# Four layers on eight cores: a first attention rebuilt with row-tiled scores and softmax sums taken on ScalarE, and a row-tiled Sinkhorn

### What is the reference?

```python
x = x + tanh(g_xattn[0]) * cross_attention(layernorm(x), ctx, Wq, Wkv, Wout, mask)    # 16 heads of 16, 120 context rows
x = x + tanh(g_ffn[0]) * ffn(layernorm(x))         # 256 -> 1024 -> 256, weights rounded to 8 bits, LoRA of rank 16
x = x + tanh(g_xattn[1]) * cross_attention(layernorm(x), ctx, Wq, Wkv)                # one head of 256
x = x + tanh(g_ffn[1]) * experts(layernorm(x))     # 16 experts, 256 -> 1024 -> 256, each takes 32 of 256 tokens

# the weights' rounding: scale = max|W| / 127; Wq = round(W / scale) * scale
# the router:
t = (x @ gate_query.T) / exp(log_temp)
for _ in range(6):
    t = t - logsumexp(t, over tokens); t = t - logsumexp(t, over experts)
gates, idx = top_k(exp(t), 32)
```

### Which lines change?

- First attention: four score pairs in place of eight chunks. Each pair is two matmuls with 64 rows each, placed in the upper and lower half of the array, over half as wide a key tile. The softmax sums come from the accumulator of each exponential instead of products with ones; a small reciprocal on DVE is spread over 16 columns for each head, transposed by PE and copied by ACT. Seven copies of transposed probabilities are on DVE and one (chunk 3) on ACT. The projection of each token tile is issued as soon as its two halves are there.
- The greatest absolute value of the second feed-forward matrix, its step size and its rounding move behind the first attention; the output bias enters as a PE product with a scaled row in place of two DVE operations.
- Second attention: centring moves from the query weights (ACT) to the product M1 (DVE); the scaled rstd and the scaling of the inverse sums are gone, and maxima and sums are kept in PSUM.
- Sinkhorn: logits, kernel and scale vector stand twice, 32 rows apart, and the two token tiles are two matmuls in different row groups and banks.
- POOL splits expert weights in portions of 2, 3, 3 and 24 halves in place of 6, 3 and 23. Small inputs are merged into one transfer, and the ffn weights' load waits for x.

```diff
+        SB = ((0, 1), (6, 7))
+        COPY_ACT = (3,)
+        RB = (4, 5, 0, 6)
...
+            sp.wait_ge(ld_x, 16)
             ld(wfc[:, 0:FF], ffn_w[:, 0:FF], ld_fc)
             ld(wfc[:, FF:], ffn_w[:, FF:KT * FF], ld_fc)
-            ld(lora_a, lora_a_w, ld_lora)
-            ld(lora_b[0:R], lora_b_w, ld_lora)
-            ld(small[:, :], small_w, ld_small)
-            ld(scal[:, :], scalars_in.rearrange("(a d) -> a d", a=1).broadcast_to([P, 5]), ld_small)
+            ld(rest[:, :], rest_w, ld_rest)
+            ld(lora_b[0:R], lora_b_w[:, 0:FF], ld_lora_b)
+            ld(bias_row[0:1], lora_b_w[0:1, FF:], ld_lora_b)
+            ld(attn1, attn1_w, ld_attn1)
             ld(wpj, ffn_w[:, KT * FF:], ld_pj)
-            ld(b_pj, b_pj_w, ld_bpj)
-            ld(attn1, attn1_w, ld_attn1)
-            ld(bpb[:, :], b_proj_in.rearrange("(a d) -> a d", a=1).broadcast_to([P, D]), ld_small)
-            ld(b2[0:E], b2_in, ld_small)
+            ld(b2[0:E], b2_in, ld_b2)
...
-            def scores(c):
-                g, n = c // 2, c % 2
-                pe.wait_ge(q_ready, g // 2 + 1)
-                pe.wait_ge(kbd_ready, g // 2 + 1)
-                if c >= 3:
-                    pe.wait_ge(s_masked, 4 * (c - 2))
-                pe.matmul(bank(SB[c % 3], 4 * C), qT[:, g // 2, n * P:n * P + P], kbd[:, g // 2, g % 2::2, :],
-                                  start=True, stop=True).then_inc(s_mm, 1)
+            def scores(p):
+
+                n, m = p // KT, p % KT
+                pe.wait_ge(q_ready, KT)
+                pe.wait_ge(kbd_ready, m + 1)
+                if p >= 2:
+                    pe.wait_ge(s_masked, 2 * HC * (p - 1))
+                for r in range(2):
+                    q = slice(64 * r, 64 * r + 64)
+                    pe.matmul(bank(SB[p % 2][r], HC * C), qT[q, m, n * P:n * P + P], kbd[q, m], start=True, stop=True,
+                              tile_position=(64 * r, 0)).then_inc(s_mm, 1)
 
...
-            def weighted(g):
-
-                m, odd = g // 2, g % 2
-                if g == 2:
+            def weighted(p):
+
+                n, m = p // KT, p % KT
+                if p == 0:
+                    pe.wait_ge(v0_ready, 1)
+                if p == 1:
                     pe.wait_ge(step_size, 1)
-                if g == 0:
-                    pe.wait_ge(v0_ready, 1)
-                    pe.wait_ge(consts, CONSTS_LATER)
-                probs_copied(pe, 2 * g)
-                probs_copied(pe, 2 * g + 1)
-                for den in range(2):
-                    for i, hd in enumerate(heads(g)):
-                        w = half_ones[0:C, odd, :] if den else Vpad[0:C, hd, :]
-                        last = pe.matmul(bank(4 + m)[32 * i:32 * i + 32, den * S:den * S + S], w, PT[0:C, g % 2, i, :],
-                                         start=(odd == 0 and den == 0), stop=(odd == 1 and den == 1),
-                                         tile_position=(0, 32 * i))
+                if p >= 2:
+                    pe.wait_ge(att_ready, p - 1)
+                probs_copied(pe, 2 * p)
+                probs_copied(pe, 2 * p + 1)
+                for odd in range(2):
+                    for j in range(4):
+                        hd = 2 * j + odd
+                        last = pe.matmul(bank(4 + m)[STRIP * j:STRIP * j + STRIP, n * P:n * P + P], Vpad[0:C, HM * m + hd, :],
+                                         PT[0:C, (2 * p + hd // HC) % 4, hd % HC, :], start=(odd == 0), stop=(odd == 1),
+                                         tile_position=(0, STRIP * j))
                 last.then_inc(pv_mm, 1)
+
+            def inverse_spread(p):
+
+                pe.wait_ge(wide_ready, p + 1)
+                pe.transpose(bank(RB[p])[:, 3 * P:], wide[:, p % 2, :], ident[:, :]).then_inc(rT_mm, 1)
+
+            def projected(n):
+
+                for m in range(KT):
+                    pe.wait_ge(att_ready, KT * n + m + 1)
+                    last = pe.matmul(bank(1 + 6 * n)[:, 0:D], attT[:, m, n * P:n * P + P], wout0T[:, m, :],
+                                     start=(m == 0), stop=(m == KT - 1))
+                last.then_inc(wo_mm, 1)
...
             for c in range(CHUNKS):
-                if c + 3 < CHUNKS:
-                    scores(c + 3)
+                if c in (1, 3):
+                    scores(2 + c // 2)
                 transposed(c)
+                if c == 2:
+                    weighted(0)
+                    inverse_spread(0)
+                    pe.wait_ge(ones_set, 1)
+                    pe_maxima_as_rows(pe, 0, 5)
                 if c == 4:
                     pe_maximum_spread(pe, 0, 5)
...
-            weighted(HG - 1)
-            pe_maxima_as_rows(pe, 1, 7)
-            pe_maximum_spread(pe, 1, 7)
-            pe.wait_ge(ld_attn1, 16)
-            for m in range(KT):
-                for n in range(NT):
-                    pe.wait_ge(att_ready, 1 if m == 0 else 2 + n)
-                    last = pe.matmul(bank(6 - 6 * n)[:, 0:D], attT[:, m, n * P:n * P + P], wout0T[:, m, :],
-                                     start=(m == 0), stop=(m == KT - 1))
-                    if m == KT - 1:
-                        last.then_inc(wo_mm, 1)
-
-
-            pe.wait_ge(step_size, 4)
-            project(7, 0, wk1, ctxT, C).then_inc(k1_mm, 1)
+                    weighted(1)
+                    inverse_spread(1)
+                if c == 6:
+                    pe.wait_ge(ld_attn1, 16)
+                    inverse_spread(2)
+                    weighted(2)
+                    projected(0)
+            inverse_spread(3)
+            weighted(3)
+            projected(1)
+
+            project(2, 0, wk1, ctxT, C).then_inc(k1_mm, 1)
...
+            def inverse(p):
+
+                n, m = p // KT, p % KT
+                dve.wait_ge(s_exp, 2 * HC * (p + 1))
+                dve.reciprocal(rsum[:, n, HM * m:HM * m + HM], esum[:, n, HM * m:HM * m + HM]).then_inc(rsum_ready, 1)
+                dve.wait_ge(rsum_ready, p + 1)
+                if p >= 2:
+                    dve.wait_ge(rT_mm, p - 1)
+                dve.tensor_copy(wide[:, p % 2, :].rearrange("p (h a) -> p h a", a=A),
+                                rsum[:, n, HM * m:HM * m + HM].unsqueeze(2).broadcast_to([P, HM, A])).then_inc(wide_ready, 1)
+
+            def normalised(p):
+
+                n, m = p // KT, p % KT
+                dve.wait_ge(pv_mm, p + 1)
+                dve.wait_ge(rT_ready, p + 1)
+                dve.tensor_tensor(attT[:, m, n * P:n * P + P], bank(4 + m)[:, n * P:n * P + P], rT[:, m, n * P:n * P + P],
+                                  ALU.mult).then_inc(att_ready, 1)
+
...
+            for c in range(CHUNKS):
+                if c + 2 < CHUNKS:
+                    masked(c + 2)
+                if c % 2 == 1:
+                    inverse(c // 2)
+                if c not in COPY_ACT:
+                    copied(c)
+                if c in (0, 1):
                     dve.wait_ge(ld_fc, 16 * 2)
-                    greatest(dve, 0, wfc, c - 2)
+                    greatest(dve, 0, wfc, c)
+                if c == 3:
+                    dve_row_maximum(dve, 0, 5)
+                    normalised(0)
                 if c == 4:
...
-                if c in (6, 7):
-                    dve.wait_ge(ld_pj, 16)
-                    greatest(dve, 1, wpj, c - 6)
-            normalised(0, 0, S, 1)
...
-            dve_row_maximum(dve, 1, 7)
-            dve_steps(dve, 1, 7)
-            for n in range(NT):
-                normalised(1, n * P, n * P + P, 2 + n)
...
+                    normalised(1)
+                if c == 6:
+                    dve.wait_ge(gates_ready, 2)
+                    added(0)
                     dve_first_stats(dve, 1, x_attn0)
+            normalised(2)
+            normalised(3)
+            dve.wait_ge(ld_pj, 16)
+            greatest(dve, 1, wpj, 0)
+            added(1)
...
-                    act.activation(Pr[:, c % 2, i, :], Sm[:, c % 2, i, :], ACT.Exp,
-                                            bias=nmax[:, c % 2, i:i + 1], scale=-1.0).then_inc(s_exp, 1)
+                    hd = HM * m + HC * r + i
+                    act.activation(Pr[:, c % 2, i, :], Sm[:, c % 2, i, :], ACT.Exp, bias=nmax[:, c % 2, i:i + 1],
+                                            scale=-1.0, accum_out=esum[:, n, hd:hd + 1]).then_inc(s_exp, 1)
...
+                if c in COPY_ACT:
                     copied(c)
...
+                if c == 2:
+                    inverse_copied(0)
+                    act.wait_ge(ld_rest, 16)
+                    act.activation(scal[:, 0:4], scal[:, 0:4], ACT.Tanh).then_inc(gates_ready, 1)
+                    act.activation(scal[:, 4:5], scal[:, 4:5], ACT.Exp, scale=-1.0).then_inc(gates_ready, 1)
+                if c == 4:
+                    inverse_copied(1)
+            inverse_copied(2)
+            inverse_copied(3)
...
-            act.wait_ge(ld_attn1, 16)
-            for k in range(KT):
```

(120 more changed lines are left out.)

266 lines of the change are left out of this document (117 added, 149 removed).

### What does the profiler show before the change?

The page is one execution under the profiler, slowest core; times in us unless marked ns, Lnnn a source line. Parts: engine busy times, 40 slices in busy tenths (PEclk is TensorE's granted clock), DMA queues, the critical chain, the costliest instruction groups (busy, mean ns, idle before and its releaser), DMA issues.

```text
span 169.0 us, 3862 instructions; the slowest of 8 cores (165.0 to 169.0 us)
## 1 busy us (share of the span) xinstructions
PE 140.7 (83%) x1558; PEld 97.6 (58%) x1559; DVE 69.3 (41%) x222; ACT 70.5 (42%) x232; POOL 82.0 (49%) x69
## 2 busy tenths in 40 slices
PE   7899964898599639857699799999987599999991
PEld 2565542465276336746544499696766358778650
DVE  2649698383667378321279794010101001101012
ACT  3148879103734413171000168664717106373520
POOL 3805682187990086119999902699619600000000
PEclk9999999579959995675557999999999659999999
DMA  6899789999999999999800029999999991000001
GB/s 159 183 294 369 165 250 363 335 339 335 328 345 337 328 343 328 343 357 326 314 16 0 0 50 355 246 310 318 322 347 333 345 306 74 0 4 4 0 0 62
DMA packets 6849, 39.01 MB, mean 231 GB/s; under 512 B 912, under 2 KB 1696, under 8 KB 2480
## 3 DMA queue, kind: packets, MB, share of 16 engines
q1 hardware_dynamic: 6832, 38.77, 70.6%
HBM read 38.51 MB, written 0.26 MB: 229 GB/s over the span
## 4 chain that ended last, share of the span: by engine, by line
PE 75%; DVE 13%; issue 5%; ACT 2%; DMA 2%; POOL 1%; DVEq 0%
PE ps L1098 19%; PE ps L1082 14%; PE ps L1034 5%; PE ps L390 4%; PE ps L1013 4%; PE ps L1107 3%; PE ps L473 2%; PE ps L683 2%; PE ps L705 2%; PE ps L1060 2%; DMA xs<-x 2%; PE ps L415 2%; PE ps L398 1%; PE ps L822 1%; DVE wmx L296 1%
## 5 line engine op out<-in xcount | busy, mean ns | idle before, releaser
L660 POOL TENSOR_TENSOR ring<-ring 128x1024 bf16<-128x1024 f32 x32 | 59.6, 1897 | 15.4 <-DMA ring<-experts 14.5
L1098 PE MATMUL ps<-ring,region 128*64 128x256 f32 x256 | 32.2, 405 | 1.0 <-issue 1.0
L1198 ACT ACTIVATE region<-ps,small 128x64 f32<-128x64 f32 x128 | 27.0, 367 | 6.5 <-PE ps L1082 6.5
L1170 DVE SCALAR_TENSOR_TENSOR region<-ps,gsl,region 128x256 bf16<-128x256 f32 x8 | 3.9, 484 | 56.6 <-ACT region L1206 53.6
L1098 PEld LDWEIGHTS ps<-ring,region 128*64 128x64 f32 x256 | 19.7, 146 | 11.9 <-issue 4.8
L1082 PEld LDWEIGHTS ps<-region,ring 128*128 128x128 bf16 x768 | 23.2, 98 | 2.6 <-issue 2.6
L1082 PE MATMUL ps<-region,ring 128*128 128x64 bf16 x768 | 24.3, 193 | 0.0
L1206 ACT ACTIVATE region<-ps,gsl 128x256 bf16<-128x256 f32 x8 | 3.8, 473 | 24.5 <-PE ps L1098 24.5
L1189 ACT ACTIVATE region<-ps 128x512 bf16<-128x512 f32 x4 | 2.4, 610 | 20.7 <-PE ps L1060 20.7
L570 ACT ACTIVATE ring<-ring,nmax 128x120 f32<-128x120 f32 x32 | 10.0, 388 | 2.2 <-DVE nmax L494 2.2
L272 POOL TENSOR_TENSOR rstd<-vpe,mhalf 128x2 f32<-128x2 f32 x4 | 2.8, 700 | 15.0 <-DVE vpe L263 15.0
(11 more groups left out here) (205 smaller groups left out, 212.4 us busy)
## 6 DMA issues: line engine op xcount, KB each, us to landing
ring<-experts SPq DMA_DIRECT2D x32, 1024.0 KB, 24.3
ring<-ffn_w SPq DMA_DIRECT2D x2, 512.0 KB, 9.7
ring<-ffn_w SPq DMA_DIRECT2D x1, 1024.0 KB, 9.0
region<-attn_w SPq DMA_DIRECT2D x1, 1024.0 KB, 11.1
ring<-attn_w SPq DMA_DIRECT2D x2, 376.0 KB, 5.7
xs<-x SPq DMA_DIRECT2D x1, 256.0 KB, 2.8
ring<-attn_w SPq DMA_DIRECT2D x1, 256.0 KB, 5.6
out<-xs SPq DMA_DIRECT2D x2, 128.0 KB, 1.9
```

Source lines behind the costliest of these rows:

```text
L660: pool.tensor_tensor(w1b[s][:, k, :, 0], w1[s][:, k, :], w1b[s][:, k, :, 1], ALU.subtract).then_inc(w1_ready, 1)
L1098: last = pe.matmul(bank(4 + r % 2)[CAP * i:CAP * i + CAP, 0:D], h[e % 4][:, j, :], w2[e % SLOTS][:, j, :], start=(j == 0), stop=(j == EF - ...
L1198: last = act.activation(h[e % 4][:, j, :], bank(e % 4)[:, j * CAP:j * CAP + CAP], ACT.Gelu_apprx_tanh, bias=b1T[:, e, j:j + 1])
```

### What were the times without the change?

| what | value |
|---|---|
| time, median of 3 (lowest to highest) | 169.48 us (168.77 to 169.57) |
| the profiled execution: its own time / span of its slowest core | 170.77 us / 169.0 us |
| PE / ACT / POOL / DVE busy | 140.7 (83%) / 70.5 (42%) / 82.0 (49%) / 69.3 us (41%) |
| mean granted TensorE clock, eight cores | 0.879 to 0.907 |
| chain of waits | PE 75%, DVE 13%, issue 5%, ACT 2%, DMA 2%, POOL 1% |
| exponentials of the first attention on ACT (L570) | 32, 10.0 us busy |
| mask and minimum on DVE (L494) | 32, 7.0 us busy |
| score matmuls (L390) | 16 records, 7.5 us busy |
| rounding of the second matrix on POOL (L377, L379) | 1,972 ns and 2,486 ns |
| second attention: scaling of rstd (L789) and of the inverse sums (L803) on DVE | 1,847 ns and 1,885 ns |
| splitting of expert weights on POOL (L660) | 32, 59.6 us busy |

### Faster or slower?

The changed kernel takes 172.57 us (median of 4, 171.78 to 173.76) where the kernel before takes 169.13 us beside it: ratio 1.02, 95% interval 1.0119 to 1.0281. It is 3.4 us slower; a gain of 5 us was forecast. In some executions the cores of one die run some per cent longer at a lower clock: the ratios leave these out, the medians in us and the profiled executions of experiments 2 to 6 don't.

The account below looks back on a forecast made before the run. The front was taken as one serial chain up to the top-k, not limited by expert weights, so savings pass to the end. Terms 2 + 1.3 + 1.8 = 5.1 us give 164.3 us, range 160.5 to 167.8.

Parts of the forecast that it names:

- a gain of 5 us: Whole kernel: the terms 2, 1.3 and 1.8 us sum to 5.1 us saved, giving 164.3 us; faster 0.88.
- By the second norm I keep 2 us: From the front through the feed-forward part to the second norm: 2 us of the first attention's 4 us gain remain.
- The first output block comes near 45.5 us, 0.6 earlier than before: Feed-forward part: late quantising loses most of the 4 us; first output block near 45.5 us, 46.1 before.
- 1 us comes back because hidden blocks run ahead: Feed-forward part: 1 us of the gain lost to late quantising is regained as hidden blocks run ahead.
- The first attention ends about 4 us earlier: First attention: exponentials end near 29 us, the new tail takes about 4, so x is ready about 4 us earlier.
- where 3 was forecast: First attention: the last exponentials, ending at 26.0 us before, end near 29 with accumulator reads and ACT's copies.
- where about 4 was forecast: First attention's new tail: transpose, copy, eight products, multiply, two matmuls and an addition, about 4 us.
- 1.3 us from the second attention and 1.8 from Sinkhorn: Second attention: the 1.86 us rstd scaling goes, 1.3 net; Sinkhorn: shorter products less doubled logits, 1.8 us.
- The forecast's terms for Sinkhorn: Sinkhorn: five later products of 1.02 us and the first shrink to about 0.65, less 0.5 for doubled logits: 1.8.
- The adverse case of the forecast: DVE and ACT wait for each other every chunk, late quantising costs 4 us never repaid: 170.8 us; slower 0.07.

Follow-up runs that it names:

- experiments 2 to 6: Changed kernel: tail reordered 170.69 us, four ACT copies 172.08, rounding freed and tail reordered 169.40, PE filled with small products 171.04; kernel before: late rounding alone 171.80.

### Why was the prediction wrong?

**The main cause of the slower time is the late rounding of the second feed-forward matrix.** With the rounding freed from its late step size, and all work kept, the kernel took 166.6 us in place of 172.6: 6.0 us less, and 1.6% less than the kernel before. Moving search and rounding behind the first attention in the kernel before, with POOL's new portions of weight splitting and nothing else of the change, made that 1.2% slower. There the move took 3.5 us out of the first attention and put 5.1 into the feed-forward layer. Before, the search, the step size and the 4.5 us of rounding on POOL ran beside the first attention. In the slowest core of the changed kernel the step size is there, and the rounding starts, 3.7 us behind the start of the first hidden block, and PE stands idle until the matrix is rounded.

**The second cause is the granted clock of the rebuilt first attention**, for which the forecast had no term. It is told below.

**"By the second norm I keep 2 us": the step that failed.** From the first score product to x after the feed-forward layer the stages sum to 52.9 us, where they were 47.5: 5.4 us lost in place of 2 kept. The forecast's own parts, a first output block 0.6 us earlier and 1 us behind it, give 1.6 and not 2. They failed in three places, which follow.

**"The first output block comes near 45.5 us, 0.6 earlier than before": wrong.** It came at 53.3 in the profiled slowest core, 46.1 before. Most of the miss is that the hidden blocks start no earlier: at 43.2 us in that core, where 36.7 was assumed. Behind them the forecast meant 8.8 us to the first output block; in the median core it took 10.3 (5.4 before). The wait for the rounding was sized well: the kernel before with only the late rounding took 8.7. The term left out is the new product with the bias row, which stands behind that wait: 1.7 us, at the low clock.

**"1 us comes back because hidden blocks run ahead": wrong in sign.** From the first output block to x the layer takes 12.9 us, 11.1 before. The granted clock decides this stage: cores that kept it at 1.00 took 11.1 us, cores in which it fell 12.4 to 13.9. It fell in all eight cores of the changed kernel, where PE had been idle while POOL rounded (in one, 0.50 from 54 to 58 us, which is 1.2 GHz). With the rounding freed it fell in four, and in the kernel before in three, so the late rounding makes it sure and isn't its only cause. The Trainium skill, TensorE: Matmul & The Clock Gate, Part 1, says that "the default state is throttled, and activity releases the throttle"; by that rule a wait of PE is paid again after its end, and these eight cores agree.

**"The first attention ends about 4 us earlier": wrong, and here the clock is what was left out.** From the first score product to x it gained 1.6 us, 25.9 in place of 27.4. Its granted clock was 0.67 to 0.91 from 16 to 34 us, core by core, 0.84 to 1.00 before. With small products of no use put into PE's waits, four cores kept 1.00 from the first score product to x and took 23.4 to 23.6, which is the gain of 4 us. That this meets the forecast is in part luck, as two errors cancel there. The exponentials of those cores end 1.3 to 1.5 us later than before, where 3 was forecast (each accumulator read takes 189 ns). The tail behind them takes 5.8 us, where about 4 was forecast.

The tail of the changed kernel took 8.0 us (11.1 before), by two causes. One is the order: in the slowest core the last chunk's copy ran at 36.3 us, though its exponentials had ended at 32.0, because PE did the first tile's projection before the last transposes, 2.0 us at the low clock, and DVE that tile's addition and statistics before the copy. The sum had these operations but not their order. The other, larger one is the clock: 8.0 us in the median core, 5.8 at 1.00 with the same order, 4.4 in two cores at 1.00 with projection and addition moved behind the last chunk. That reordering made the kernel 1.9 us faster, the small products about 1.5.

**The gain that the front does show is not the rebuild's.** The old attention, with only the second matrix's search taken out of it, needs 23.9 us from the first score product to x; the rebuilt one, also without it, needs 25.9, and the old one with it 27.4. So taking out the search was worth 3.5 us, and the rebuild took 2.0 back. The clock accounts for these 2.0: the old form without the search kept 1.00 in all eight cores, and where the rebuilt form kept it too it took 23.4 to 23.6. Part of the 3.5 is the clock as well, as the tail of the kernel before ran at 0.59 to 0.70.

**"1.3 us from the second attention and 1.8 from Sinkhorn": right in sum, not in its parts.** The stretch from x after the feed-forward layer to the end of Sinkhorn fell from 25.4 to 22.4 us: 1.5 to the first exponential of the second attention, where a 1.86 us DVE operation is gone, 0.5 from there to the first Sinkhorn product, and 1.0 in the iterations. A pair of products takes 0.64 in place of 1.02, as forecast, but the rest of an iteration grows by about 0.2, for which there was no term. The forecast's terms for Sinkhorn also add up to about 1.6 and not 1.8.

**The adverse case of the forecast**, with 170.8 us, had two parts. That the late rounding would cost 4 us which later stages don't repay came true. That DVE and ACT would wait for each other at each chunk isn't shown: with three more of the eight copies on ACT the kernel took 172.1 us, which can't be told from 172.6, and in cores whose clock stayed at 1.00 the front did end as much earlier as forecast.

**What stays open.** The stages sum to 2.3 us and so does, nearly, the difference of the median cores; the times differ by 3.4, which are those of the slowest core. Why cores of the changed kernel lie further apart (163.8 to 170.1 us, 165.0 to 169.0 before) was not isolated. Freeing the rounding and reordering the tail don't add up: together they took the ratio to 0.9845, with the rounding alone 0.9838. In part this is because POOL splits weights when the layer norm needs it; two later stages grew too, for no known reason. An early search and rounding that keep the reference's values weren't tried in the changed kernel, nor were the merged loads and the new portions of weight splitting run alone. Nor was it tried to keep the clock up and reorder the tail at once.

### What carries over to other kernels?

Before work is moved behind a stage, ask when its last consumer wants it: with 4.5 us of rounding in front of a PE that then waited, the kernel was 6 us slower than with the same rounding done early. When a stage is rebuilt, sum the tail by each engine's program order and not by its operations, and compare the new form with the old one without the work that was moved away at the same time, and core by core at the same granted clock. Where saved PE work turns into waits, look at the granted clock before the new form is blamed: here it accounts for all of the 2 us that the new form seemed to cost.

### What did the runs show of the hardware?

Products of no use, put in PE's waits, made the kernel about 1.5 us faster: on core 3 the granted clock from 22 to 28 us was 0.70 without them and 1.00 with them. In one execution of the kernel before, the stage from the first output block to x took 11.1 us in the five cores that kept 1.00 and 12.7 in the three where the clock fell.

A DVE operation on 256 numbers took 1.67 us in place of 0.18 while POOL ran a tensor_tensor; before the change a like one took 1.86 us there. The Trainium skill, GPSIMD Engine Reference, Specifications, names SBUF interfaces shared with VectorE, with contention for DVE instructions in a 2-port perf mode; these two operations fit that, though no row tells their mode. Not every DVE instruction waits: a statistics operation on 128x256 numbers took its usual 0.43 us beside a split just before.
